# A two-layer graph network: edges compacted in interleaved halves, own values transposed into a bank of their own, two reorderings

## What was changed

Preparation: the edge words of a partition are compacted in two halves of 294 columns, eight from each half in a turn; the four instructions of a turn are interleaved, so that none follows directly on the one whose result it needs. The number of turns is now set by the fullest half. Stage A: the copy of the transposed tile, the product and what follows come one tile later in the pipeline, and the scatters are paced by both tiles of a pair. Stage B: the last sort turn is placed between the tiles that sort and those that don't; the writes of a turn are paced a turn later, and those of the last turn by the last tiles. Stage C: the second half of the neighbour sums stands behind the value product. Stage E: the node's own values go through a transpose into `own_ps` instead of being added by a product with the identity in `mean_ps`; VectorE adds them to the copied mean; the one-hot is made a tile ahead, in four instructions, from float32 lanes.

```diff
@@ preparation, VectorE @@
-                    v.reduce_sum(edge_count[:, :], apart[:, :], axis=AX.X).then_inc(counted, 1)
+                    link(v.reduce_sum(half_count[:, :], apart[:, :].rearrange("p (h c) -> p h c", h=2), axis=AX.X))
+                    v.reduce_max(half_most[:, :], half_count[:, :], axis=AX.X).then_inc(counted, 1)
+                    v.reduce_sum(edge_count[:, :], half_count[:, :], axis=AX.X)
...
-                    link(v.tensor_scalar(rounds_f[:, 2:3], most[:, :], 1.0, float(TAKEN - 1), ALU.max, ALU.add))
+                    link(v.tensor_scalar(rounds_f[:, 2:3], most[:, :], 1.0, float(SLOTS - 1), ALU.max, ALU.add))
...
-                    link(v.tensor_scalar(rounds[:, 2:3], rounds[:, 2:3], 4, None, ALU.logical_shift_right))
+                    link(v.tensor_scalar(rounds[:, 2:3], rounds[:, 2:3], 3, None, ALU.logical_shift_right))
...
+                    half = COLS // 2
+                    dve.sem_inc(replaced, 2)
                     with dve.Fori(0, takes) as i:
                         for h in range(2):
-                            v.max(out=best[:, :], in_=words[:, :]).then_inc(best_ready, 1)
+                            hold(dve, replaced, i * 2 + (h + 1))
+                            v.max(out=best[h][:, :], in_=words[:, h * half:(h + 1) * half]).then_inc(best_ready, 1)
+                        for h in range(2):
                             hold(dve, best_ready, i * 2 + (h + 1))
-                            v.tensor_copy(found[:, bass.ds(i * TAKEN + h * SLOTS, SLOTS)], best[:, :].bitcast(I32))
-                            v.match_replace(out=words[:, :], in_to_replace=best[:, :], in_values=words[:, :],
-                                            imm_value=NONE).then_inc(replaced, 1)
-                            hold(dve, replaced, i * 2 + (h + 1))
+                            here = words[:, h * half:(h + 1) * half]
+                            v.tensor_copy(found[:, bass.ds(i * TAKEN + h * SLOTS, SLOTS)], best[h][:, :].bitcast(I32))
+                            v.match_replace(out=here, in_to_replace=best[h][:, :], in_values=here, imm_value=NONE).then_inc(replaced, 1)
@@ stage A, ScalarE (TensorE and VectorE alike: product 2 -> 3, counting 4 -> 5) @@
-                        if at(1) is not None:
-                            i, u = at(1)
+                        if at(2) is not None:
+                            i, u = at(2)
                             act.wait_ge(turned[u], i + 1)
@@ stage B, TensorE (VectorE alike) @@
-                    with pe.Fori(beside, plan.bodies) as b:
-                        body(b, False)
-                    for t in range(plan.bodies * BODY, NT):
-                        mix_tile(t // 2, t % 2)
                     with pe.Fori(0, after) as s:
                         for m in range(TAKEN):
                             sort_column(s + beside, m)
...
+                    with pe.Fori(beside, plan.bodies) as b:
+                        body(b, False)
+                    for t in range(plan.bodies * BODY, NT):
+                        mix_tile(t // 2, t % 2)
@@ stage B, GpSimd: what paces the writes @@
+                    def a_turn_later(i, m):
+                        hold(pool, hot_ready_s, i * TAKEN + (TAKEN + m + 1))
+                    def by_the_last_tiles(i, m):
+                        turn, u = divmod(NT - TAKEN // 2 - 3 + m // 2, 2)
+                        pool.wait_ge(y_ready[u], turn + 1)
@@ stage C, TensorE @@
+                    if at(7) is not None:
+                        project(at(7), 2)
                     if at(3) is not None:
                         sums(at(3), 1)
-                    if at(7) is not None:
-                        project(at(7), 2)
@@ stage E, TensorE @@
-                    wait_past(pe, mean_t_ready, t * 2 + (kc - 1))
+                    wait_past(pe, mean_t_ready, t * 2 + kc)
                     for j in range(ROWS):
-                        nc.tensor.matmul(mean_ps[kc][:, j * P:(j + 1) * P], kv[w][:, j, D + kc * P:D + (kc + 1) * P], hot[w][:, j, :],
-                                         start=True, stop=False)
-                        last = nc.tensor.matmul(mean_ps[kc][:, j * P:(j + 1) * P], mine[w][:, j, kc * P:(kc + 1) * P],
-                                                ident[:, :], start=False, stop=True)
+                        nc.tensor.matmul(mean_ps[:, j * P:(j + 1) * P], kv[w][:, j, D + kc * P:D + (kc + 1) * P], hot[w][:, j, :],
+                                         start=True, stop=True)
+                    for j in range(ROWS):
+                        last = nc.tensor.transpose(own_ps[:, j * P:(j + 1) * P], mine[w][:, j, kc * P:(kc + 1) * P], ident[:, :])
@@ stage E, VectorE: add_own(at(3), 0) behind attention(2) and the one-hot, add_own(at(3), 1) behind layered(1) @@
+                def add_own(at, kc):
+                    t, u = ring_tile(at), at[1] % 2
+                    dve.wait_ge(mean_copied, t * 2 + (kc + 1))
+                    v.tensor_tensor(mean_t[u][:, kc, :], own_ps[:, :], mean_t[u][:, kc, :], ALU.add).then_inc(mean_t_ready, 1)
...
-                    if at(0) is not None:
-                        t, s = ring_tile(at(0)), in_ring(at(0), SHORT)[0]
...
-                        v.tensor_tensor(hot_h[s][:, :, :], lane[:, 0:P].unsqueeze(1).to_broadcast([P, ROWS, P]),
-                                        slot_lane[:, bass.ds(t * ROWS, ROWS)].unsqueeze(2).to_broadcast([P, ROWS, P]),
-                                        ALU.is_equal).then_inc(hot_h_ready, 1)
+                    if at(-1) is not None:
+                        t, s = ring_tile(at(-1)), in_ring(at(-1), SHORT)[0]
...
+                        for j in range(ROWS):
+                            last = v.tensor_scalar(hot_h[s][:, j, :], lane[:, 0:P], slot_lane[:, bass.ds(t * ROWS + j, 1)], None, ALU.is_equal)
```

More of the change, by code:

```diff
@@ L75, in __init__ @@
         self.bodies = self.tiles // BODY
-        self.most_takes = max(4, -(-self.per_part // TAKEN))
+        self.most_takes = max(4, -(-self.cols // TAKEN))
         self.wide = min(15, self.most_takes) * TAKEN
@@ L250, in build @@
         one_col = sb("one_col", [P, 1])
-        slot_lane = sb("slot_lane", [P, NT * ROWS], F16)
+        slot_lane = sb("slot_lane", [P, NT * ROWS])
         slot_node = sb("slot_node", [P, NT * ROWS])
@@ L345, in build @@
             vchain = sem("prep_vector_chain")
-            best = sb("edge_best", [P, SLOTS], where=part)
+            best = [sb(f"edge_best{h}", [P, SLOTS], where=part) for h in range(2)]
+            half_count = sb("half_count", [P, 2], where=part)
+            half_most = sb("half_most", [P, 1], where=part)
             best_ready = sem("edge_best_ready")
@@ L456, in _ @@
                     pool.wait_ge(counted, 1)
-                    pool.partition_all_reduce(most[:, :], edge_count[:, :], P, bass.bass_isa.ReduceOp.max).then_inc(most_ready, 1)
+                    pool.partition_all_reduce(most[:, :], half_most[:, :], P, bass.bass_isa.ReduceOp.max).then_inc(most_ready, 1)
                     pool.wait_ge(w_peak_ready, 1)
@@ L553, in _ @@
                     takes = dve.value_load(rounds[0:1, 2:3], min_val=0, max_val=plan.most_takes - 3) + 3
+                    half = COLS // 2
+                    dve.sem_inc(replaced, 2)
                     with dve.Fori(0, takes) as i:
                         for h in range(2):
-                            v.max(out=best[:, :], in_=words[:, :]).then_inc(best_ready, 1)
+                            hold(dve, replaced, i * 2 + (h + 1))
+                            v.max(out=best[h][:, :], in_=words[:, h * half:(h + 1) * half]).then_inc(best_ready, 1)
+                        for h in range(2):
                             hold(dve, best_ready, i * 2 + (h + 1))
-                            v.tensor_copy(found[:, bass.ds(i * TAKEN + h * SLOTS, SLOTS)], best[:, :].bitcast(I32))
-                            v.match_replace(out=words[:, :], in_to_replace=best[:, :], in_values=words[:, :],
-                                            imm_value=NONE).then_inc(replaced, 1)
-                            hold(dve, replaced, i * 2 + (h + 1))
+                            here = words[:, h * half:(h + 1) * half]
+                            v.tensor_copy(found[:, bass.ds(i * TAKEN + h * SLOTS, SLOTS)], best[h][:, :].bitcast(I32))
+                            v.match_replace(out=here, in_to_replace=best[h][:, :], in_values=here, imm_value=NONE).then_inc(replaced, 1)
+                    hold(dve, replaced, takes * 2 + 2)
                     linked = [0]
@@ L762, in _ @@
                     for k in range(WIDTH):
-                        if k % per_pair == 0 and k > 0:
-                            pool.wait_ge(hn_ready[0], k // per_pair)
+                        pair, c = divmod(k, per_pair)
+                        if c == 0 and pair > 0:
+                            pool.wait_ge(hn_ready[0], pair)
+                        if c == per_tile:
```

(76 more changed lines are left out.)

## What the kernel has to compute

```python
h = relu(layernorm(x))
# layer 1: an MLP with batch norm, then a degree-normalised sum over edges
h = h @ w1.T + b1
h = relu((h - h.mean(0)) * rsqrt(h.var(0) + eps) * gamma + beta)
xw = (h @ w2.T + b2) @ w_gcn.T
deg = segment_sum(1, dst_with_loops); dinv = rsqrt(deg)
x = x + segment_sum(xw[src] * dinv[src] * dinv[dst], dst) + b_gcn
# layer 2: attention over the edges of a node, 8 heads of 32
h = relu(layernorm(x))
q, k, v = (h @ Wq + bq) * scale, h @ Wk + bk, h @ Wv + bv
s = sum_over_head(q[src] * k[dst])
a = exp(s - segment_max(s, src)[src]); a = a / segment_sum(a, src)[src]
x = x + segment_sum(a * v[dst], src) @ Wo + bo
```

## The kernel as it stood

| what | before |
|---|---|
| time, median of 3 runs | 3611.09 us (3610.61 to 3611.95) |
| profiled execution: its own time, its span | 3609.34 us, 3607.6 us |
| mean granted TensorE clock over the span | 0.951 |
| busy of the span: PE, DVE, ACT, POOL | 88%, 81%, 74%, 54% |
| stage A, 360 to 450 us: PE, DVE, ACT busy of 90 us; DMA share | 84.98, 75.90, 77.66; 0.58 |
| stage B with sorting, 810 to 900 us: the same | 86.64, 71.34, 82.58; 0.87 |
| joint of B and C, 1170 to 1260 us: the same | 30.20, 44.48, 25.18; 0.28 |
| stage C, 1620 to 1710 us: the same | 86.63, 77.48, 66.49; 0.85 |
| stage E, 2700 to 2790 us: the same | 90.00, 81.55, 76.07; 0.68 |
| one column of the column-by-column sum: gather, wait for it, wait before the scatter, scatter | 1.0, 3.8, 5.3, 1.6 us |

### Profiler output for the unedited kernel

How to read it: one execution, slowest core, us unless ns; L and a number is a source line. 1 busy time by engine, 2 the same in 40 slices (tenths; PEclk the granted TensorE clock), 3 DMA queues, 4 the chain that set the end, 5 groups by cost and what they waited for, 6 DMA issues and landing times. The chain is left out here.

```text
span 3607.6 us, 83559 instructions
## 1 busy us (share of the span) xinstructions
PE 3177.1 (88%) x20978; PEld 2594.5 (72%) x20978; DVE 2911.8 (81%) x7964; ACT 2663.3 (74%) x7851; POOL 1957.8 (54%) x1649
## 2 busy tenths in 40 slices
PE   0399999799998369999999999966999999999998
PEld 0144444477776148888888888855999999999998
DVE  7788888687773448888888888866999999999996
ACT  0288888599999257777777777734888888888887
POOL 0244444155550367777777777725555555555552
PEclk6699999899999669999999999987999999999999
DMA  1255555488888258888888888846666666666663
GB/s 33 72 198 202 200 199 200 152 307 308 308 308 321 94 203 310 310 309 308 309 308 310 310 310 308 305 155 209 231 234 233 235 231 233 237 235 236 234 233 111
DMA packets 335120, 861.23 MB, mean 239 GB/s; under 512 B 97962, under 2 KB 152401, under 8 KB 322506
## 3 DMA queue, kind: packets, MB, share of 16 engines
q1 hardware_dynamic: 241082, 678.75, 52.6%
q0 software_dynamic: 65744, 78.93, 7.5%
q10 hardware_dynamic: 28224, 102.77, 7.0%
HBM read 521.95 MB, written 416.51 MB: 260 GB/s over the span
## 5 line engine op out<-in xcount | busy, mean ns | idle before, releaser
L2175 ACT ACTIVATE e_mine<-e_mine,e_attention 128x32 f32<-128x32 f32 x3136 | 684.8, 308 | 57.5 <-DVE e_attention L2313 57.2
L1698 PE MATMUL c_qkv_ps<-w_qkv_hi,c_ht_hi 128*128 128x256 f16 x2352 | 642.0, 273 | 0.0
L1698 PE MATMUL c_qkv_ps<-w_qkv_lo,c_ht_hi 128*128 128x256 f16 x2352 | 642.0, 273 | 0.0
L1698 PE MATMUL c_qkv_ps<-w_qkv_hi,c_ht_lo 128*128 128x256 f16 x2352 | 641.9, 273 | 0.0
L2130 POOL DMA_INDIRECT e_kv<-kv_table,e_near x392 | 421.0, 1074 | 127.8 <-issue 100.7
L1590 POOL DMA_INDIRECT c_got<-y_table,c_near x392 | 395.0, 1008 | 110.0 <-issue 95.0
L2122 POOL TENSOR_TENSOR e_kv<-e_kv,e_part_of 128x1024 f32<-128x1024 f32 x98 | 188.4, 1922 | 411.1 <-DVE e_part_of L2336 411.1
L2190 PE MATMUL e_out_ps<-w_out,e_mean_t 128*128 128x256 f32 x1568 | 392.8, 380 | 0.0
L835 PE MATMUL a_h_ps<-a_ht,w_t 128*128 128x512 f32 x784 | 360.7, 603 | 29.8 <-ACT h L783 29.5
L1098 PE MATMUL mix_ps<-w_mix,hb 128*128 128x256 f32 x1568 | 359.0, 383 | 27.1 <-ACT hb L1067 27.1
L765 POOL DMA_INDIRECT dst_slots<-dst_word,dst_goal x240 | 233.6, 973 | 266.7 <-ACT a_hn L801 194.4
(11 more groups left out here) (423 smaller groups left out, 8113.3 us busy)
## 6 DMA issues: line engine op xcount, KB each, us to landing
kv_table<-c_kv SPq DMA_DIRECT2D x98, 1024.0 KB, 6.7
h_table<-h ACTq DMA_DIRECT2D x98, 512.0 KB, 2.6
h<-h_table SPq DMA_DIRECT2D x98, 512.0 KB
y_table<-y_out ACTq DMA_DIRECT2D x98, 512.0 KB
agg_table<-agg_out SPq DMA_DIRECT2D x98, 512.0 KB
c_agg<-agg_table SPq DMA_DIRECT2D x98, 512.0 KB, 4.5
x_table<-c_x SPq DMA_DIRECT2D x98, 512.0 KB
q_table<-c_q SPq DMA_DIRECT2D x98, 512.0 KB, 4.2
```

The lines of the kernel that those rows point to most:

```text
L1698: last = nc.tensor.matmul(qkv_ps[n][:, j * D:(j + 1) * D], h[u][:, kc, j * P:(j + 1) * P], wt[:, kc, n * D:(n + 1) * D], start=m == 0, sto ...
L2175: last = nc.scalar.activation(of_head, of_head, ACT.Copy, scale=attention[u][:, j, h, 0:1])
```

## Timing with the edit

The kernel now needs 1.4% less time.

The changed kernel takes 3558.56 us (median of 6 runs, 3557.0 to 3560.07) where the kernel before, timed beside it, takes 3610.85 us. The ratio is 0.9856, with a 95% interval of 0.9843 to 0.9869: 52 us faster, less than half of the 115 us forecast. The profiled execution took 3562.0 us, its span is 3560.0 us, and its mean granted clock 0.956 against 0.951.

A forecast was written before the change was run, and what follows sets the result against it. The prediction took a VectorE chain to bound preparation and TensorE stage E, with VectorE setting E's pace afterwards. Its terms, 30 - 5 + 30 + 20 + 10 + 30 = 115 us less, gave 3496 us, 8 times in 10 between 3430 and 3560.

The forecast's parts named there:

- Preparation, forecast 30 us: Edge compaction on VectorE: two halves of 294 columns, 30 instruction pairs at about 465 and 450 ns, waits hidden; 30 us less.
- the 5 us for the extra turn: Stage B: 15 turns in place of 14, as each half has its own fullest partition; sorting about 5 us longer.
- Stage A, forecast 10 us: Stage A: the later copy hides part of the 29.5 us that the product waits for h; 10 us less.
- The last sort turn and the joint: End of stage B: with the turn earlier, the writes pass beside the last tiles; 30 us less, net of the turn.
- Stage C, forecast 20 us: Stage C: moving the second half sum hides TensorE's 47 us wait for c_agg; DMA may take half back; 20 us less.
- Stage E, forecast 30 us: Stage E: transposes relieve TensorE, at its limit; VectorE then sets the pace at about 11.05 us a tile; 30 us less.
- The way to a much slower kernel: Half partition over 120 edges: 16 turns pass the list's 240 columns, edges count as unsorted, some 6600 us; slower overall 0.09.

## Afterwards

### Why the prediction was wrong

The main cause of the 52 us is the compaction of the edges. Done in two interleaved halves of 294 columns it ends 35.3 us earlier: 449 and 445 ns an instruction in place of 774 and 755, with the waits between them nearly gone. Put alone into the kernel before, it made it 30 us faster (3579.33 us). The joint of stages B and C brought 16 us more, net.

The direction was right, and 3558.56 us lies just inside the upper end of the range of 3430 to 3560 us; but the forecast of 115 us was over twice the gain. Two steps failed most. In stage E the forecast put the price of a longer instruction loop at nothing: 30 us forecast, 5.6 us lost. In stage C it took TensorE's wait for what limits the stage: 20 us forecast, nothing gained. Together they are 56 of the 63 us that are missing.

- **Preparation, forecast 30 us, measured 35.3 us: right.** The sizes forecast from halving the columns were 465 and 450 ns, close to the 449 and 445 measured. The whole compaction, put at 66 us before and 36 after, took 62.2 and 26.2 us. That there would be 15 turns was right too, and so was the 5 us for the extra turn: with the preparation alone, 35.0 us at the end of the compaction were 30.0 us in the median time.
- **Stage A, forecast 10 us, measured 1.7 us.** The step was that a later copy hides part of TensorE's 29.5 us of waiting for h. That wait fell to 21.5 us only, and a tile from 5.26 to 5.19 us, which gives 5 us from the first product to the last. The product also comes one tile later in the pipeline, so the first one gained only 31.8 of the 35.3 us; with the preparation alone it gained 34.9. The forecast left out this longer start. Against the kernel with the preparation alone, stage A ends 3 us earlier.
- **The last sort turn and the joint, forecast 30 us less 5 for the 15th turn, measured 16 us.** The mechanism was right: from the last product of B to the slot table it is 13.4 us in place of 52.5, a gain of 39.1 us. The term that was mis-sized is the price of the turn itself. Of some 40 us of turn and writes behind the stage the forecast counted 30 as gained, which leaves 10 for the turn. It costs 20: the tile beside it takes 24.7 us in place of 4.8, since TensorE and VectorE work through the 16 columns by turns and mix nothing meanwhile. With the 15th turn the products of stage B span 513.8 us in place of 490.6, and 23 of the 39 us are gone.
- **Stage C, forecast 20 us, measured nothing (0.6 us lost).** The step that failed is "TensorE waits 47 us for c_agg; moving the second half sum hides it". The wait was a symptom. VectorE and ScalarE held each other to 11.14 us a tile: VectorE's shifts, ScalarE's four normalisations behind them, their transposes on TensorE, ScalarE's second copy of the transposed tile, and VectorE's second subtraction, which waited 1.0 us in each tile for that copy. TensorE only waited at another semaphore: from 1500 to 2200 us, 26.6 us for `c_agg` became 29.1 us for `c_ht_lo`. With VectorE's reduction to `c_raw` (1.21 us a tile) moved into that wait, and nothing else, the changed kernel took 3494.77 us in one run, and a tile 10.46 us. That VectorE's order set the pace is shown by this; the chain of steps around it is read from the waits. DMA, by which the forecast had halved its term, then moved 326 GB/s, 309 in the changed kernel.
- **Stage E, forecast 30 us, measured 5.6 us lost.** The arithmetic held: VectorE sets the pace, and five of six tiles take 11.1 to 11.2 us in place of 11.4. The step that failed is that nothing but this work would set the time: the price of the code was put at nothing. The change lengthens VectorE's loop from 290 to 333 instructions a turn, and behind the branch of each turn VectorE's sequencer then stands for 2.8 us until its instructions have been loaded again, 0.3 us before; the tile there takes 12.9 us. With the loop cut to 315 instructions (GpSimd puts the lanes of a tile at a fixed place) the loads stayed, a turn took 68.3 us and the kernel 3557.09 us. With that loop moved by 70 instructions as well, the loads vanished, a turn took 66.6 us, and the kernel 3533.52 us, 25 us less than the changed kernel. A tile is then 11.1 us, where the forecast had 11.05, and stage E spans 1115.4 us against 1141.9 before: 26 us of the forecast's 30.

That the loop of 290 paid nothing was visible before, as was its length; that 333 would pay wasn't. The way to a much slower kernel that the forecast named, a half of a partition with over 120 edges, didn't occur: 15 turns are 240 columns, just what the list holds.

The Trainium skill, Runtime: NRT & Kernel Launch, section "Instruction fetch mechanics", says that a taken branch whose target has left the window of two blocks of 16 KiB forces a fetch before the engine goes on. The trace agrees that there is such a fetch, at 1.0 us behind the branch. It doesn't bear out the blocks for VectorE: these loads have 8192 bytes, 128 instructions of 64 bytes. Counted from the program's start, the loop of 333 instructions moved by 84 lies within two blocks of 16 KiB, so by the page's rule its branch would force no fetch; yet it was loaded again in every turn.

### What to carry to other kernels

A wait of the busiest engine isn't its price: follow who waits for whom until the ring closes, and fill the wait inside the ring. When one engine's limit is lifted, look at the loop of the one that takes over, at its length in instructions too: idle time marked "issue" behind a branch, with instruction loads in every turn, can eat a gain. Here 18 instructions fewer and a shift by 70 brought it back together, and neither did alone. A serial piece moved from the end of a stage to its middle can still stop the stage (20 us here), and then only what ran behind it, the writes and the table, is gained.

### What the runs showed of the hardware

In stage E VectorE's sequencer resumes 0.3 us behind a loop's branch when the loop's instructions are still there, and 2.8 us behind it when they are loaded again, in packets of 8192 bytes, five a turn. A loop of 290 instructions paid nothing; one of 333 paid, also when moved by 84 or 128 instructions; one of 315 paid, and when moved by 70 it didn't. With a shift of 84 the later loads of a turn came at 19, 45 and 68 us in place of 12, 34 and 62, and with a shift of 128 at 12, 34 and 62 again: the loads follow blocks of 128 instructions. By a count of the built program, and counting blocks of 128 instructions from its start, the two that paid nothing have 68 instructions between their end and the next block boundary, the moved one of 333 has 36, and the unmoved one of 315 has 10. The unmoved 333 reaches 8 instructions into a fourth block; the other four loops lie in three blocks each, so the number of blocks alone doesn't decide. This fits a sequencer that loads ahead of what it runs and drops the head of the loop for it, but the rule was only argued: no run varied the room behind the end by itself. ScalarE's loop of 309 instructions in the same stage paid nothing in any run (0.24 us behind the branch), and its place wasn't varied.
